# Dispatched rows that carry x, mean and inverse deviation, and FFN results stored as whole rows

### Which function is being tuned?

```python
def ffn(inputs):                               # 8 experts, capacity 320, hidden width 512
    probs = softmax(tokens @ gate_w.T)
    expert = argmax(probs)                     # one expert for each token
    keep = rank_in_expert < capacity           # a token over capacity gets nothing
    h = relu(dispatch(tokens) @ w1 + b1)
    return probs * combine(h @ w2 + b2)

x = x + 0.5 * ffn(layernorm(x))
x = x + tanh(attention(layernorm(x)) @ Wo + bo)   # 16 heads of 64, causal, 4 batches of 512
x = x + 0.5 * ffn(layernorm(x))
```

### What does the change do?

The dispatched row is 132 instead of 130 values long and holds x itself, the token number, the weight, the mean and the inverse deviation. `X` takes over that layout, so that GpSimd dispatches straight from it. Behind each load, VectorE normalises the rows into new tiles (`XM`, `XMR`), and TensorE transposes those. VectorE weighs the result and adds the x of the row in one operation, two of 128 x 128 in place of one of 128 x 256. Both FFNs store it plainly, into `xmid`, which a DRAM-to-DRAM copy has filled with x, and into `out`. Behind the first FFN `xmid` is loaded straight into `X`; `G` and its addition are gone. In batches 2 and 3 of the attention one tile is dispatched behind the two differences of each of the steps 2 to 5, where all four stood between the differences of step 3.

The diff, cut (left out: the other tile declarations, names of arguments, slices of `X` that follow from its layout):

```diff
--- before.py
+++ after.py
@@ -44,7 +44,7 @@
-NUM, WT, ROW = P, P + 1, P + 2
+NUM, WT, MEAN, RSTD, ROW = P, P + 1, P + 2, P + 3, P + 4
@@ -101,16 +101,15 @@
-        ytok = nc.dram_tensor("ytok", [NTOK, P], F32, kind="Internal").ap()
+        xmid = nc.dram_tensor("xmid", [NTOK, P], F32, kind="Internal").ap()
...
-        out_rows = out.rearrange("b s d -> (b s) d")
-        ytok_v = ytok.rearrange("(t p) d -> p t d", p=P)
-
-
-        X = sb("X", [P, NT, P], F32)
-        XN = sb("XN", [P, NT, ROW], F32)
-        G = sb("G", [P, NT, P], F32)
+        x_rows, out_rows = x_d.rearrange("b s d -> (b s) d"), out.rearrange("b s d -> (b s) d")
+        xmid_v = xmid.rearrange("(t p) d -> p t d", p=P)
+
+
+        X = sb("X", [P, NT, ROW], F32)
+        XN = sb("XN", [P, NT, P], F32)
@@ -266,9 +265,9 @@
-                        sp.dma_start(out_v[:, GT * g:GT * g + GT, :], X[:, GT * g:GT * g + GT, :]).then_inc(S["rows_kept"], 16)
+                        sp.dma_start(out_v[:, GT * g:GT * g + GT, :], X[:, GT * g:GT * g + GT, 0:P]).then_inc(S["rows_kept"], 16)
...
-                    sp.dma_start(ytok.rearrange("(p j) d -> p j d", p=P), empty[:, 0:NT, 0:P]).then_inc(S["rows_kept"], 16)
+                    sp.dma_start(xmid.rearrange("(p j) d -> p j d", p=P), x_rows.rearrange("(p j) d -> p j d", p=P)).then_inc(S["rows_kept"], 16)
@@ -283,7 +282,7 @@
-                        sp.dma_start(G[:, GT * g:GT * g + GT, :], ytok_v[:, GT * g:GT * g + GT, :]).then_inc(gsem[g], 16)
+                        sp.dma_start(X[:, GT * g:GT * g + GT, 0:P], xmid_v[:, GT * g:GT * g + GT, :]).then_inc(gsem[g], 16)
@@ -327,11 +326,11 @@
-                                            XN[:, first_tile + t, :], None).then_inc(S["scattered"], 16)
+                                            X[:, first_tile + t, :], None).then_inc(S["scattered"], 16)
...
-                rows, kept = ((ytok, 16), (out_rows, 16 * (NG + 1)))[phase]
+                rows, kept = ((xmid, 16), (out_rows, 16 * (NG + 1)))[phase]
@@ -340,8 +339,7 @@
-                                                y, None, bounds_check=NTOK - 1, oob_is_err=False,
-                                                **({"compute_op": ALU.add} if phase else {})).then_inc(y_sc[e % 2], 16)
+                                                y, None, bounds_check=NTOK - 1, oob_is_err=False).then_inc(y_sc[e % 2], 16)
@@ -367,7 +365,7 @@
-            def step(b, r, score=True, between=None):
+            def step(b, r, score=True, between=None, behind=None):
@@ -375,12 +373,21 @@
                     between()
                 if score:
                     p_low(i - 1, 1 - u)
+                if behind:
+                    behind()
 
             def batch_inv_std(b):
                 inv_std(NS + NG + b, 0, GT)
 
             def batch_dispatch(b):
                 dispatch(NS + b, 1, GT * b, GT)
+
+            def dispatch_tile(b, t):
+                if t == 0:
+                    pool.wait_ge(S["idx_ready"], NS + b + 1)
+                at = GT * b + t
+                pool.indirect_dma_start(disp[1], bass.IndirectOffsetOnAxis(ap=idx[:, at:at + 1], axis=0),
+                                        X[:, at, :], None).then_inc(S["scattered"], 16)
 
             inv_std(NS, 0, GT)
             inv_std(NS + 1, 0, GT)
@@ -392,7 +399,8 @@
-                    step(b, r, between={3: lambda: batch_dispatch(b - 2), 4: lambda: batch_inv_std(b - 1)}.get(r))
+                    step(b, r, between=(lambda: batch_inv_std(b - 1)) if r == 4 else None,
+                         behind=(lambda: dispatch_tile(b - 2, r - 2)) if 2 <= r < 2 + GT else None)
@@ -578,12 +586,13 @@
-                    pe.wait_ge(xe_in[e], 16 * (phase + 1))
+                    pe.wait_ge(S["xm_ready"], n0 + e + 1)
+                    if n0 + e:
+                        pe.wait_ge(S["xe_ready"], n0 + e)
...
-                        last = nc.tensor.transpose(tT[:, P * j:P * j + P], XE[e][:, j, 0:P], identf[:])
+                        last = nc.tensor.transpose(tT[:, P * j:P * j + P], XM[e % 2][:, j, :], identf[:])
...
-                        pe.wait_ge(xr_in[e // 2], 32 * (phase + 1))
-                        last = nc.tensor.transpose(tT[:, MAIN:MAIN + P], XR[e // 2][:, 0:P], identf[:])
+                        last = nc.tensor.transpose(tT[:, MAIN:MAIN + P], XMR[:], identf[:])
@@ -870,30 +879,30 @@
-                    last = dve.bn_stats(st[:, k0 + t, :], X[:, bass.ds(first_tile + t, 1), :].rearrange("p a d -> p (a d)"))
+                    last = dve.bn_stats(st[:, k0 + t, :], X[:, first_tile + t, 0:P])
...
-                for t in range(k0, k0 + tiles):
-                    last = dve.bn_aggr(mv[:, t, :], st[:, t, :])
+                for t in range(tiles):
+                    last = dve.bn_aggr(X[:, first_tile + t, MEAN:ROW], st[:, k0 + t, :])
...
-                dve.tensor_scalar(ve[:, a], mv[:, a, 1], EPS, None, ALU.add).then_inc(S["var_ready"], 1)
+                dve.tensor_scalar(ve[:, a], X[:, first_tile:first_tile + tiles, RSTD], EPS, None, ALU.add).then_inc(S["var_ready"], 1)
...
-            def ln_scale(n, k0, tiles):
+            def ln_scale(n, first_tile, k0, tiles):
...
-                s.done(dve.scalar_tensor_tensor(rstd[:, a], rb[:, a], 1.5, r0[:, a], ALU.add, ALU.mult))
+                s.done(dve.scalar_tensor_tensor(X[:, first_tile:first_tile + tiles, RSTD], rb[:, a], 1.5, r0[:, a], ALU.add, ALU.mult))
...
-            def ln_apply(dst, first_tile, k0, tiles, done):
+            def ln_apply(dst, first_tile, tiles, done):
...
-                    xt = X[:, bass.ds(first_tile + t, 1), :].rearrange("p a d -> p (a d)")
-                    last = dve.tensor_scalar(dst[:, t, 0:P], xt, mv[:, k0 + t, 0:1], rstd[:, k0 + t:k0 + t + 1],
+                    row = X[:, first_tile + t, :]
+                    last = dve.tensor_scalar(dst[:, t, 0:P], row[:, 0:P], row[:, MEAN:RSTD], row[:, RSTD:ROW],
@@ -920,7 +929,7 @@
-                dve.tensor_scalar(XN[:, bass.ds(first_tile, tiles), WT], pr[:, a], 0.5, None, ALU.mult)
+                dve.tensor_scalar(X[:, first_tile:first_tile + tiles, WT], pr[:, a], 0.5, None, ALU.mult)
@@ -942,6 +951,21 @@
             def experts(phase, between=None):
                 n0 = E * phase
 
+                def normalise_rows(e):
+                    dve.wait_ge(xe_in[e], 16 * (phase + 1))
+                    if n0 + e >= 2:
+                        dve.wait_ge(S["xe_ps"], n0 + e - 1)
+                    for j in range(2):
+                        row = XE[e][:, j, :]
+                        last = dve.tensor_scalar(XM[e % 2][:, j, :], row[:, 0:P], row[:, MEAN:RSTD], row[:, RSTD:ROW],
+                                                 ALU.subtract, ALU.mult)
+                    if e % 2 == 0:
+                        dve.wait_ge(xr_in[e // 2], 32 * (phase + 1))
+                        row = XR[e // 2]
+                        last = dve.tensor_scalar(XMR[:], row[:, 0:P], row[:, MEAN:RSTD], row[:, RSTD:ROW],
+                                                 ALU.subtract, ALU.mult)
+                    last.then_inc(S["xm_ready"], 1)
+
                 def tokens(e):
                     dve.wait_ge(S["xe_ps"], n0 + e + 1)
                     if e % 2:
@@ -953,17 +977,17 @@
 
                 def outputs(e):
                     n, u = n0 + e, e % 2
-                    dve.wait_ge(xe_in[e], 16 * (phase + 1))
-                    if u:
-                        dve.wait_ge(xr_in[e // 2], 32 * (phase + 1))
                     if n >= 2:
                         dve.wait_ge(*scattered_by(n - 2))
                     dve.wait_ge(S["back_ps"], n + 1)
                     o = P * u
-                    last = dve.tensor_tensor(Y[u][:], cx[:, o:o + MAIN].rearrange("p (j d) -> p j d", d=P),
-                                             XE[e][:, :, WT:ROW].broadcast_to([P, 2, P]), ALU.mult)
+                    for j in range(2):
+                        row = XE[e][:, j, :]
+                        last = dve.scalar_tensor_tensor(Y[u][:, j, :], cx[:, o + P * j:o + P * j + P], row[:, WT:MEAN], row[:, 0:P],
+                                                        ALU.mult, ALU.add)
                     if u:
-                        last = dve.tensor_scalar(YR[:], cx[:, 0:P], XR[e // 2][:, WT:ROW], None, ALU.mult)
+                        row = XR[e // 2]
+                        last = dve.scalar_tensor_tensor(YR[:], cx[:, 0:P], row[:, WT:MEAN], row[:, 0:P], ALU.mult, ALU.add)
                     last.then_inc(S["y_ready"], 1)
 
                 def split_weights(e):
@@ -973,13 +997,19 @@
                     dve.scalar_tensor_tensor(WL[:, part], Wf[:, part], am[:, 4:5], WH[:, part], ALU.mult,
                                              ALU.subtract).then_inc(S["w_split"], 1)
 
+                normalise_rows(0)
+                normalise_rows(1)
                 tokens(0)
+                normalise_rows(2)
                 tokens(1)
+                normalise_rows(3)
                 if between:
```

(29 more changed lines are left out.)

### Where does the old version spend its time?

How to read it: one execution, slowest core, us unless ns; L and a number is a source line. 1 busy time by engine, 2 the same in 40 slices (tenths; PEclk the granted TensorE clock), 3 DMA queues, 4 the chain that set the end, 5 groups by cost and what they waited for, 6 DMA issues and landing times.

```text
span 489.8 us, 11094 instructions
## 1 busy us (share of the span) xinstructions
PE 402.5 (82%) x4555; PEld 299.9 (61%) x4555; DVE 305.4 (62%) x734; ACT 244.9 (50%) x361; POOL 214.6 (44%) x173
## 2 busy tenths in 40 slices
PE   2645999428889999999999978999989988489990
PEld 1432677204667888587878666878577854237760
DVE  5883243655899877479898289798289892301210
ACT  1100454204767788387777456777467731016440
POOL 6463045620544453154434273534174524202787
PEclk9997699855999999999999999999999999779995
DMA  7913343161000000000000010000010001044643
GB/s 219 333 50 90 99 138 107 42 206 81 1 3 2 3 3 2 1 24 2 3 1 3 5 40 3 1 3 3 0 47 1 3 1 44 13 112 120 132 73 28
DMA packets 29194, 24.98 MB, mean 51 GB/s; under 512 B 3082, under 2 KB 25665, under 8 KB 28888
## 3 DMA queue, kind: packets, MB, share of 16 engines
q1 hardware_dynamic: 23008, 17.91, 12.4%
q0 software_dynamic: 4544, 4.22, 4.3%
q10 hardware_dynamic: 1592, 2.14, 1.2%
HBM read 15.29 MB, written 9.51 MB: 51 GB/s over the span
## 4 chain that ended last, share of the span: by engine, by line
PE 52%; DVE 26%; issue 8%; POOL 7%; DMA 4%; ACT 1%; ACTq 1%; SPq 0%; DVEq 0%; POOLq 0%
DVE Pl L1090 7%; PE sc L726 7%; DVE Ph L1085 7%; PE sc L596 7%; PE pj L695 6%; PE tT L775 4%; PE pj L605 4%; PE cx L758 4%; POOL out L342 3%; PE cx L760 3%; PE cx L759 3%; PE pj L705 3%; PE tT L554 3%; POOL disp L329 2%; PE pj L726 2%
## 5 line engine op out<-in xcount | busy, mean ns | idle before, releaser
L726 PE MATMUL sc<-Tq,Tk 64*128 64x128 f32 (+2 forms) x640 | 78.6, 345 | 0.0
L758 PE MATMUL cx<-Vh,Ph 128*128 128x65 f16 x640 | 65.1, 195 | 14.8 <-DVE Pl L1090 7.3
L758 PEld LDWEIGHTS cx<-Vh,Ph 128*128 128x128 f16 x640 | 58.2, 97 | 21.3 <-DVE cn L1099 7.5
L726 PEld LDWEIGHTS sc<-Tq,Tk 64*128 64x128 f32 x640 | 62.3, 187 | 11.6
L1085 DVE CAST Ph<-Pf 128x1024 f16<-128x1024 f32 (+1 forms) x48 | 49.7, 1036 | 31.4 <-ACT Pf L501 31.2
L759 PE MATMUL cx<-Vl,Ph 128*128 128x64 f16 x640 | 64.8, 193 | 0.0
L760 PE MATMUL cx<-Vh,Pl 128*128 128x65 f16 x640 | 64.6, 193 | 0.0
L759 PEld LDWEIGHTS cx<-Vl,Ph 128*128 128x128 f16 x640 | 58.6, 98 | 0.3
L760 PEld LDWEIGHTS cx<-Vh,Pl 128*128 128x128 f16 x640 | 58.7, 97 | 0.0
L428 ACT ACTIVATE hT<-sc,RT 128x320 f32<-128x320 f32 x64 | 33.7, 527 | 44.7 <-PE sc L596 44.0
L360 POOL TENSOR_TENSOR Vl<-Tv,Vh 128x512 f16<-128x512 f32 x16 | 19.4, 1213 | 74.0 <-ACT Vh L493 74.0
(11 more groups left out here) (196 smaller groups left out, 1028.9 us busy)
## 6 DMA issues: line engine op xcount, KB each, us to landing
W<-in_L_ffn_w SPq DMA_DIRECT2D x32, 256.0 KB, 2.7
disp<-empty SPq DMA_DIRECT2D x2, 1300.0 KB, 7.6
XE<-disp SPq DMA_DIRECT2D x16, 130.0 KB, 2.3
ytok<-empty SPq DMA_DIRECT2D x1, 1024.0 KB
G<-ytok SPq DMA_DIRECT2D x4, 256.0 KB, 3.4
out<-X SPq DMA_DIRECT2D x4, 256.0 KB
XR<-disp SPq DMA_DIRECT2D x16, 32.5 KB, 2.0
X<-in_L_attn_states SPq DMA_DIRECT2D x2, 256.0 KB, 3.2
```

Of the source, the lines that this page charges most:

```text
L726: m = mm(score_bank(h, c)[:, o + x:o + y], Tk[u][half(h), q:q + P], Tq[u][half(h), q + x:q + y], start=False, stop=last and (c, h) != (2, 0))
L758: mm(cx[:, o:o + HD + 1], Ph[u][:, h, a:a + P], Vh[u][:, kt, h, :], start=kt == 0, stop=False)
```

### How long did it take before?

| what | value |
|---|---|
| time, median of 3 runs | 488.85 us (487.86 to 491.42) |
| profiled execution, its own time | 491.53 us |
| its span in the profile | 489.8 us |
| busy: TensorE matmul, weight load | 402.5 us (82%), 299.9 us (61%) |
| busy: VectorE, ScalarE, GpSimd | 305.4 us (62%), 244.9 us (50%), 214.6 us (44%) |
| mean granted TensorE clock | 0.934 of full speed |
| VectorE busy between 140 and 170 us | 27.14 of 30 us |
| VectorE busy between 440 and 465 us | 4.59 of 25 us |
| TensorE busy between 440 and 465, and between 465 and 490 us | 24.86 and 11.74 of 25 us |

### Faster or slower?

The kernel now needs 2.5% less time.

The changed kernel takes 476.66 us (median of 4 runs, 474.96 to 477.60); the kernel before took 488.36 us beside it (median of 4, 487.31 to 491.42). The ratio is 0.9747 with a 95% interval of 0.9693 to 0.9800: 11.7 us less. A ratio compares fast runs alone: of all runs one, 486.40 us with only the plain stores changed, was slow and counts in its median but not in its ratio.

What follows compares the result with a forecast made beforehand. GpSimd's end stores, VectorE and GpSimd in attention, and token loads at each FFN's start were taken to set the pace; 488.85 - 3 - 4 - 2 + 2 = about 481.5 us, between 476.5 and 486.5.

Steps and rivals of the forecast that it cites:

- all four terms: Whole kernel: last FFN's stores 3 us less, attention dispatches 4 less, add of G 2 less, normalisation 2 more.
- spreading the dispatches in the attention: Attention, batches 2 and 3: one dispatch a step fits GpSimd's idle gaps; 2 us less per batch, 4 together.
- The step that failed: Attention: four dispatches hold GpSimd's Pl difference; spread, each should fit idle gaps of 1 to 3 us.
- Plain stores in the last FFN: Kernel's end: stored plainly, the last FFN copies the first's 34.5 us instead of 37.4; about 3 us less.
- The addition behind the first FFN: Ahead of and early in the attention: the add of G goes, 0.9 us four times; taken as 2 us less.
- The normalisation behind the loads: Start of each FFN: normalising rows costs 0.34 us per tile, about 1 us per FFN, 2 us together.
- the feared way to 495 us: FFNs: VectorE delays TensorE 0.4 us or more at sixteen experts, spreading gives nothing; chance of slower 0.04.
- The longer row: Dispatched rows: their greater length costs nothing visible.
- the copy of x into `xmid`: Filling xmid with x: costs nothing visible.

Runs made afterwards that it cites:

- spread alone: Kernel before, with only the dispatches spread, one tile in each of steps 2 to 5 behind both differences; 482.39 us, ratio 0.9870.
- packed: Kernel after, with all four dispatches of a batch put back between the two differences of step 3; 480.91 us, ratio 0.9867.

### Why was the prediction right in direction and too small?

The forecast was 481.5 us, a gain of 7.4; the kernel takes 476.66 us, a gain of 11.7 (ratio 0.9747, 0.9693 to 0.9800), at the very edge of the range of 476.5 to 486.5 us. The signs of all four terms held; two of them were too small, by 1 to 3 us and by 2 us. (The terms as they stand add up to 481.85 us, 0.35 more than the forecast.)

**Main cause: spreading the dispatches in the attention, forecast 4 us; 5.0 to 6.1 by itself, and 6.9 in the two traces.** The forecast took "2 us off the path per batch" and did not work it out from rows. The stretches that hold the dispatches (from the `Vl` of step 3 in batch 2 to that in batch 3, and on to the last `Vl`) fell from 74.49 to 70.11 us in batch 2 and from 40.11 to 37.62 us in batch 3, 4.4 and 2.5 us. With this part alone in the old kernel they fell by 6.1 us and the kernel took 482.39 us against 486.63; with it undone in the new kernel 5.0 us came back and the kernel took 480.91 us. The step that failed treated the four dispatches as a delay of GpSimd alone, to be set against its idle gaps. What costs is VectorE: four dispatches in a row push GpSimd's two differences onto operations of VectorE, which then stand still. In batch 2 a difference of 128x512 took 4.26 us where it otherwise takes 0.69; in batch 3 a cast of 128x512 took 2.35 us instead of 0.42, and the difference behind it 1.49. VectorE is on the path there: for 19 us around the long difference the chain of waits holds its work and nothing of GpSimd's. So what is paid for is VectorE's stretched time, which GpSimd's delay brings about. With one dispatch a step nothing is pushed far enough: placed between the differences or behind them, the time is the same (70.10 and 70.11 us). With all four behind them, 1.1 us a batch is lost; with all four between them, 2.5 us. The remaining 0.8 us (spread alone) to 1.85 us (packed) of batch 2 came with the rest of the change, through how other operations of the two engines happened to meet two steps later (a cast of 128x1024 took 2.67 us before, 2.57 with the dispatches spread alone and 0.68 after). Why they met otherwise with the new rows stays open, and this part of the gain is luck.

**Plain stores in the last FFN, forecast 3 us, measured 4.9 with nothing else changed (the addition of x left out).** The forecast was right that the time of twenty stores (0.57 us each, 11 us) does not come back, since TensorE sets the pace. It did so already with the adding stores: from the first to the thirteenth store 24.40 us went by before and 24.42 with only this changed, GpSimd waiting the longer, up to 2.85 us. What comes back is that of the last eight stores, which follow each other without waiting: 13.01 us before, 9.01 with only this changed, seven times 0.57. First to last store took 33.43 us then and 33.41 in the full change. The term was mis-sized twice. The length was copied from the first FFN's 34.53 us, whose last eight stores hold one of 1.25 us, a wait of 0.61 and a store of 1.48 where the last FFN has 0.98, 0.30 and 0.98, 1.1 us together: 4.0 us came back and not 2.9. And the landing of the last store was left out: from its start to the end 3.53 us before, 2.60 us after. Of these 0.93 us, 0.57 are the store itself (1.55 us against 0.98), the rest lies behind it.

**The addition behind the first FFN, forecast 2 us, about right.** The stretch from the first to the fourth `Vl` fell by 1.86 us. The four additions of 128x512 that are gone were not alike: three took about 0.69 us, and one that fell beside a difference of GpSimd took 1.61 us. Timeline of VectorE, kernel before:

```profile
138.56 1.61 DVE L1059 TENSOR_TENSOR X<-X,G 128x512 f32<-128x512 f32 x1
```

Another 0.7 us stood in the chain ahead of the attention. No run left out this addition by itself.

**The normalisation behind the loads, forecast as a cost of 2 us, held.** In the last FFN the way from the dispatch to the first hidden matmul grew from 10.44 to 11.41 us, and without the normalisation it took 10.28 us. In the first FFN that matmul started at 48.49 us instead of 47.38, with the dispatches only 0.17 us later, and at 47.43 without the normalisation. Everything up to the first `Vl` together, this cost and the addition saved, took 0.43 us longer at the same mean clock (118.81 us against 118.38 with only the plain stores changed, 0.89 of full speed in both), but that can't be told from nothing: four kernels that do the same up to there reached it between 118.77 and 120.58 us. No cost per expert appeared: VectorE's 7.43 busy us of 25 left room for it. So the feared way to 495 us, TensorE delayed at each expert, did not come about (495 counted none of the forecast's other terms; with those of the stores, the addition and the start of each FFN it is 492). The longer row, priced at nothing, cost nothing where the rows show it: the last four dispatches span 3.87 us in both kernels. No run left out the copy of x into `xmid`.

Together, the 0.43 us taken as they stand: 0.43 - 1.86 - 4.38 - 2.49 + 1.07 - 4.00 - 0.93 = -12.2 us on the traces, against -11.7 in the medians. The +1.07 is the way from the last `Vl` to the last FFN's first store, about what the normalisation costs there.

### What carries over to other kernels?

Where two engines hold each other up, moving work on one that is not the bottleneck changes how long the other's operations take; look for operations of one shape whose durations differ, and price a delay by these and not by the delayed engine's idle time. Spread short GpSimd jobs one to a step rather than in a row: here it was the spreading that paid, and the exact place within a step only mattered while all four stood together. Where a stage is to run like an earlier one, take over its pace but price its tail and the landing of its last transfer for themselves: shorter stores paid only where they stood in a row at the end.

### What was not expected of the hardware?

**The granted clock early in the kernel differs from run to run of the same instructions.** Up to the last FFN the kernel with only the plain stores changed runs what the kernel before runs, yet its first `Vl` started at 118.38 us and the other's at 122.85. TensorE in the two profiles (length, PE busy, PEclk, DMA share, GB/s), the kernel before first:

```profile
52.00:54.00 2.00, 1.44 (x4) 0.50 0.67 202
...
112.00:116.00 4.00, 2.72 (x6) 0.50 0.13 55
```

```profile
52.00:54.00 2.00, 1.44 (x8) 1.00 0.61 174
...
112.00:116.00 4.00, 3.00 (x24) 0.83 0.00 0
```

After the idle stretch between dispatch and first FFN, and after that between FFN and attention, the clock stands at 0.50 (1.2 GHz), and it came back to 2.4 GHz several us earlier in one run than in the other. This 4.5 us is the rest of the 16.6 us between the spans before and after. The timed runs of the kernel before go with it: 491.43 us at a mean clock of 0.938, 486.3 at 0.948 and 483.65 at 0.955. The Trainium skill, "TensorE: Matmul & The Clock Gate", section "What's actually happening", calls the number of slow matmuls run-variable for one and the same kernel; these two profiles agree, with the clock at 0.50 and at 1.00 between 52 and 54 us.

**Dispatches and tiny operations are held up too.** The same indirect store of 128 rows took 0.96 us in most places and 1.82 or 1.86 us beside VectorE's casts and differences. An operation of VectorE on only 128x4 elements took 1.53 us beside a difference of GpSimd where it takes 0.17.
